# One pass over the exponentials for values and denominators, with a transfer between them

## The edit

`vblk` holds for each head 16 columns of values and 16 of ones, so one pass gives a head's sums in 16 rows and its denominators in the next 16. The two heads of a pair now take the two halves of the bank's columns instead of sharing rows. The logarithm takes all 128 rows of both halves (a scale and a bias by row turn the rows of sums into ln(1)), the exponential follows in place, and a transfer moves rows 16 to 127 of the reciprocals onto rows 0 to 111, so that they line up with the sums for the division. The projection's weights are spread over 128 rows with zeros between, in two parts, loaded by eight transfers instead of one, and the projection contracts twice. The order of the calls is changed on all engines.

```diff
-            pool.memset(C.vblk[q][:, :, :, :], 0.0).then_inc(set_up, 1)
-        pool.memset(C.oblk[:, :, :], 0.0).then_inc(set_up, 1)
...
+            pool.memset(C.vblk[q][:, :, :, :], 1.0).then_inc(set_up, 1)
...
+    def rows_of_ones():
+        dve.wait_ge(set_up, IDENT_READY)
+        by_half = C.ident[:, :].rearrange("p (g r) -> p g r", r=32)
+        for k in range(2):
+            dve.tensor_reduce(C.half_rows[:, k:k + 1], by_half[:, :, HD - HD * k:2 * HD - HD * k], AX.XY, ALU.add)\
+               .then_inc(rows_ready, 1)
+        for p in range(2):
+            dve.memset(C.oT[p][96:D, :, :], 0.0).then_inc(rows_ready, 1)
...
-    load(C.w_proj[:, :, :], of("proj_w").rearrange("l p n -> p l n"))
+    sp.wait_ge(C.set_up, PROJ_ZERO)
+    for a in range(HEADS):
+        g, j = a // 2, a % 2
+        load(C.w_proj[32 * g:32 * g + HD, :, j, :], of("proj_w")[:, HD * a:HD * a + HD, :].rearrange("l p n -> p l n"))
...
+    def over_to_values(i):
+        sp.wait_ge(rden_ready, i + 1)
+        if i >= 2:
+            sp.wait_ge(projected, i - 1)
+        else:
+            sp.wait_ge(M.rows_ready, 4)
+        sp.dma_start(oT[i % 2][0:LAST_SHARE, :, :], rden[HD:D, :, :]).then_inc(swapped, 16)
...
-        for j in range(2):
-            out = vblk[q4][:, :, j::2, HD * j:HD * j + HD]
...
+        dve.tensor_tensor(vblk[q4][:, :, :, 0:HD], av_bank[0:CP, v_cols].rearrange("p (c a d) -> p c a d", c=2, d=HD),
+                          C.b_v[:, l, :].rearrange("p (a d) -> p a d", d=HD).unsqueeze(1).broadcast_to([CP, 2, HEADS, HD]),
+                          ALU.add).then_inc(v_ready, 1)
...
-        dve.tensor_tensor(oT[p][:, :], pv_bank[:, 0:NTP], rden[:, :], ALU.mult).then_inc(o_ready, 1)
+        dve.wait_ge(swapped, 16 * i + 16)
+        share = oT[p][0:LAST_SHARE, :, :]
+        dve.tensor_tensor(share, pv_bank[0:LAST_SHARE, 0:2 * NTP].rearrange("p (j t) -> p j t", j=2), share, ALU.mult).then_inc(o_ready, 1)
...
-        act.activation(lden[:, :], pv_bank[:, NTP:2 * NTP], ACT.Ln).then_inc(logged, 1)
+        if i == 0:
+            act.wait_ge(M.rows_ready, 2)
+        if i >= 1:
+            act.wait_ge(swapped, 16 * i)
+        act.activation(rden[:, :, :], pv_bank[:, 0:2 * NTP].rearrange("p (j t) -> p j t", j=2), ACT.Ln,
+                       scale=C.half_rows[:, 0:1], bias=C.half_rows[:, 1:2]).then_inc(logged, 1)
         act.wait_ge(logged, i + 1)
-        if i >= 1:
-            act.wait_ge(o_ready, i)
-        act.activation(rden[:, :], lden[:, :], ACT.Exp, scale=-1.0).then_inc(rden_ready, 1)
+        act.activation(rden[:, :, :], rden[:, :, :], ACT.Exp, scale=-1.0).then_inc(rden_ready, 1)
...
         for j in range(2):
             for g in range(PAIRS):
-                lhs = vblk[q4][0:nk, c_, 2 * g + j, :] if what == 0 else oblk[0:nk, j, :]
-                mm = pe.matmul(pv_bank[32 * g:32 * g + 32, what * NTP:(what + 1) * NTP], lhs,
-                               E[c_][0:nk, g, j, :], start=(c_ == 0 and what == 0 and j == 0),
-                               stop=(c_ == 1 and j == 1), skip_group_check=True)
...
+                mm = pe.matmul(pv_bank[32 * g:32 * g + 32, j * NTP:(j + 1) * NTP], vblk[q4][0:nk, c_, 2 * g + j, :],
+                               E[c_][0:nk, g, j, :], start=(c_ == 0 and j == 0), stop=(c_ == 1 and j == 1),
+                               skip_group_check=True)
...
         for c_ in range(2):
-            mm = pe.matmul(out_bank[0:CP, c_ * D:(c_ + 1) * D], oT[p][:, c_ * CP:(c_ + 1) * CP],
-                           C.w_proj[:, l, :], start=True, stop=True)
+            for j in range(2):
+                mm = pe.matmul(out_bank[0:CP, c_ * D:(c_ + 1) * D], oT[p][:, j, c_ * CP:(c_ + 1) * CP],
+                               C.w_proj[:, l, j, :], start=(j == 0), stop=(j == 1))
...
                 L.store_guard(8)
+                L.over_to_values(7)
```

More of the change, by code:

```diff
@@ L430, in make_layer_weights @@
     C.by_column = sb("by_column", [D, 8, DEPTH])
+    C.half_rows = sb("half_rows", [D, 2])
+    C.oT = [sb(f"oT{p}", [D, 2, NTP]) for p in range(2)]
     C.b_v = sb("b_v", [CP, DEPTH, D])
@@ L486, in make_layers @@
     E = [ph.sb(f"E{c}", [CP, PAIRS, 2, NTP]) for c in range(2)]
-    lden, rden = ph.sb("lden", [D, NTP]), ph.sb("rden", [D, NTP])
-    oT = [ph.sb(f"oT{p}", [D, NTP]) for p in range(2)]
+    rden, oT = ph.sb("rden", [D, 2, NTP]), C.oT
     mid = [ph.sb(f"mid{p}", [128, 2, NTP]) for p in range(2)]
@@ L784, in scores_for_max, with values @@
         mm.then_inc(max_sum, 1)
-    def values(i, c_, what):
+    def values(i, c_):
         q4 = i % STACKS
[L788 to L795, removed]
+        pe.wait_ge(exped, 8 * i + 4 * c_ + 4)
+        if c_ == 0:
+            pe.wait_ge(v_ready, i + 1)
+            if i >= 1:
+                pe.wait_ge(o_ready, i)
         nk = KROWS[c_]
@@ L1813, in _ @@
                 L.low_parts(6)
-                L.maximum(5, 4)
-                L.values_with_bias(5)
-                for u in range(5, 8):
+                for u in range(4, 8):
                     L.maximum(5, u)
@@ L2195, in _ @@
                 L.first_scaled(6)
-                for u in range(2, 6):
-                    L.exponential(4, u)
+                L.exponential(4, 2)
+                L.exponential(4, 3)
                 L.high_parts(6)
+                L.exponential(4, 4)
+                L.exponential(4, 5)
+                L.second_scaled(3)
                 L.exponential(4, 6)
-                L.second_scaled(3)
+                L.exponential(4, 7)
                 L.hidden(3)
-                L.exponential(4, 7)
@@ L2203, in _ @@
                 L.guard(5)
                 L.one_over_denominators(4)
+                L.exponential(5, 0)
+                L.exponential(5, 1)
                 L.first_scaled(7)
-                for u in range(0, 4):
+                for u in range(2, 5):
                     L.exponential(5, u)
                 L.high_parts(7)
-                L.exponential(5, 4)
-                L.exponential(5, 5)
+                for u in range(5, 8):
+                    L.exponential(5, u)
                 L.second_scaled(4)
@@ L2223, in _ @@
                 L.second_scaled(5)
                 L.hidden(5)
-                L.exponential(6, 7)
                 L.guard(7)
-                L.round_first_experts()
                 L.one_over_denominators(6)
                 L.first_scaled(9)
-                for u in range(0, 4):
+                L.exponential(7, 0)
+                L.exponential(7, 1)
+                L.high_parts(9)
+                for u in range(2, 8):
                     L.exponential(7, u)
-                L.high_parts(9)
@@ L2233, in _ @@
-                L.exponential(7, 4)
-                L.exponential(7, 5)
                 L.second_scaled(6)
                 L.hidden(6)
-                L.exponential(7, 6)
-                L.exponential(7, 7)
                 L.guard(8)
-                L.round_second_experts()
                 L.one_over_denominators(7)
+                L.exponential(8, 0)
+                L.exponential(8, 1)
                 L.first_scaled(10)
-                for u in range(0, 5):
+                L.exponential(8, 2)
@@ L2244, in _ @@
+                L.exponential(8, 3)
+                L.high_parts(10)
+                for u in range(4, 8):
                     L.exponential(8, u)
-                L.high_parts(10)
-                for u in range(5, 8):
-                    L.exponential(8, u)
+                L.one_over_denominators(8)
                 L.guard(9)
@@ L2250, in _ @@
                 L.hidden(7)
-                L.one_over_denominators(8)
-                for u in range(0, 5):
-                    L.exponential(9, u)
+                L.exponential(9, 0)
+                L.exponential(9, 1)
+                L.round_first_experts()
+                L.exponential(9, 2)
+                L.exponential(9, 3)
                 L.first_scaled(11)
+                L.exponential(9, 4)
                 L.exponential(9, 5)
@@ L2257, in _ @@
                 L.exponential(9, 6)
+                L.exponential(9, 7)
                 L.second_scaled(8)
                 L.hidden(8)
-                L.exponential(9, 7)
                 L.guard(10)
                 L.one_over_denominators(9)
+                L.round_second_experts()
+                for u in range(0, 5):
+                    L.exponential(10, u)
                 L.first_scaled(12)
-                L.exponential(10, 0)
-                L.exponential(10, 1)
                 L.high_parts(12)
-                for u in range(2, 6):
+                for u in range(5, 8):
                     L.exponential(10, u)
@@ L2321, in _ @@
                 J.turned_rows(0)
-                for u in range(4, 7):
+                for u in range(4, 8):
                     L.exponential(15, u)
+                L.one_over_denominators(15)
                 L.second_scaled(14)
-                L.exponential(15, 7)
                 L.hidden(14)
                 J.copy_m(0)
```

(125 more changed lines are left out.)

1098 lines of the change are left out of this document (524 added, 574 removed).

## What the kernel has to compute

```python
h = concat([cls, patches @ conv_w + conv_b], 1) + pos_embed            # 197 tokens of 128
for i in range(4):                                                      # the layers
    y = layernorm(h, ln1_w[i], ln1_b[i])
    q, k, v = split_heads(y @ qkv_w[i] + qkv_b[i])                      # 8 heads of 16
    attn = softmax(einsum('bhnd,bhmd->bhnm', q, k) * 16 ** -0.5)
    o = einsum('bhnm,bhmd->bhnd', attn, v)                              # heads side by side: 128
    h = h + (o @ proj_w[i] + proj_b[i])
    h = h + gelu(layernorm(h, ln2_w[i], ln2_b[i]) @ fc1_w[i] + fc1_b[i]) @ fc2_w[i] + fc2_b[i]
h = concat([layernorm(h, norm_w, norm_b), tree_encoding(x_txt)], 1)     # 197 + 77 rows
h = h + joint_attention(_layernorm(h))
h = h + top2_of_8_experts(_layernorm(h))
```

## Where the time went without the edit

| what | before |
|---|---|
| median of 3 runs (lowest to highest) | 377.12 us (375.41 to 378.93) |
| the profiled execution's own time | 376.64 us |
| its span (slowest core) | 374.9 us, cores 371.0 to 374.9 |
| busy: TensorE, its weight loads | 326.2 us (87%), 270.5 us (72%) |
| busy: VectorE, ScalarE, GpSimd | 273.3 us (73%), 210.1 us (56%), 108.1 us (29%) |
| chain that ended last | PE 39%, DVE 18%, issue 12%, SPq 10%, DMA 8%, POOL 6%, ACT 6% |
| TensorE by 40 slices, tenths busy | 0389989999997978898798799998898999999995 |
| division (L643), starts in 100:240 | eleven, first at 107.3 us, last at 237.1 us |

### One profiled run, no edit

How to read it: one execution, slowest core, us unless ns; L and a number is a source line. 1 busy time by engine, 2 the same in 40 slices (tenths; PEclk the granted TensorE clock), 3 DMA queues, 4 the chain that set the end, 5 groups by cost and what they waited for, 6 DMA issues and landing times.

```text
span 374.9 us, 8335 instructions; the slowest of 8 cores (371.0 to 374.9 us)
## 1 busy us (share of the span) xinstructions
PE 326.2 (87%) x3007; PEld 270.5 (72%) x3007; DVE 273.3 (73%) x937; ACT 210.1 (56%) x431; POOL 108.1 (29%) x199
## 2 busy tenths in 40 slices
PE   0389989999997978898798799998898999999995
PEld 0388876767776867676677577776676799898994
DVE  8437536477875777767679767968867789999993
ACT  2116142468875878887577677785735234534341
POOL 8001002132321322133154433474863502010000
PEclk9999996699998999999899999999999999999998
DMA  5754552323243331211121122000000303030500
GB/s 102 137 87 93 157 164 70 112 76 115 63 137 113 74 90 40 67 46 35 55 68 33 35 68 68 1 3 2 1 2 1 122 1 122 2 122 2 151 16 17
DMA packets 31427, 25.00 MB, mean 67 GB/s; under 512 B 6154, under 2 KB 30067, under 8 KB 30873
## 3 DMA queue, kind: packets, MB, share of 16 engines
q1 hardware_dynamic: 30390, 23.88, 23.3%
q10 hardware_dynamic: 995, 0.58, 0.9%
HBM read 14.01 MB, written 0.60 MB: 39 GB/s over the span
## 4 chain that ended last, share of the span: by engine, by line
PE 39%; DVE 18%; issue 12%; SPq 10%; DMA 8%; POOL 6%; ACT 6%; DVEq 0%; POOLq 0%; ACTq 0%
PE bank L346 5%; PE bank L1456 5%; PE bank L1465 5%; DMA kst<-att_parts 5%; SPq L522 5%; PE bank L781 4%; PE bank L800 3%; PE bank L1216 3%; SPq L515 3%; PE bank L821 3%; PE bank L768 3%; DVE att_negm L589 2%; DVE att_xm L665 2%; SPq L146 2%; DMA emb_w<-in_L_tok_conv_w_dram 2%
## 5 line engine op out<-in xcount | busy, mean ns | idle before, releaser
L589 DVE TENSOR_REDUCE att_negm<-bank 99x2 f32<-99x394 f32 x128 | 68.6, 559 | 20.8 <-PE bank L781 20.1
L695 ACT ACTIVATE att_E<-bank 99x396 f32<-99x396 f32 (+1 forms) x128 | 58.8, 499 | 23.5 <-PE bank L768 21.5
L781 PE MATMUL bank<-kst,qst 112*99 112x198 f32 x256 | 50.8, 294 | 8.4 <-DMA kst<-att_parts 6.7
L768 PE MATMUL bank<-qst,kst 114*99 114x198 f32 (+1 forms) x256 | 47.0, 285 | 2.0 <-DMA qst<-att_gmax 1.5
L781 PEld LDWEIGHTS bank<-kst,qst 112*99 112x99 f32 x256 | 34.8, 174 | 18.1 <-DMA kst<-att_parts 8.8
L768 PEld LDWEIGHTS bank<-qst,kst 114*99 114x99 f32 (+1 forms) x256 | 33.1, 173 | 6.8 <-ACT att_E L695 2.6
L546 POOL TENSOR_TENSOR att_ve<-att_mv,eps 99x2 f32<-99x2 f32 x16 | 3.1, 195 | 100.8 <-DVE att_mv L603 100.8
L800 PE MATMUL bank<-att_E,vblk 98*32 98x198 f32 (+1 forms) x512 | 29.4, 349 | 1.7 <-ACT att_E L695 1.5
L800 PE MATMUL bank<-att_E,oblk 98*32 98x198 f32 (+1 forms) x512 | 29.2, 347 | 0.0
L346 PE MATMUL bank<-emb_w,emb_img 112*98 112x128 f32 x128 | 23.8, 348 | 5.8 <-DMA emb_w<-in_L_tok_conv_w_dram 5.6
L346 PEld LDWEIGHTS bank<-emb_w,emb_img 112*98 112x98 f32 x128 | 22.8, 265 | 6.2 <-DMA emb_w<-in_L_tok_conv_w_dram 5.7
(11 more groups left out here) (218 smaller groups left out, 812.9 us busy)
## 6 DMA issues: line engine op xcount, KB each, us to landing
qst<-att_parts SPq DMA_DIRECT2D x48, 99.0 KB, 2.8
kst<-att_parts SPq DMA_DIRECT2D x96, 49.5 KB, 2.3
tail_spread<-weights_dram SPq DMA_DIRECT2D x4, 1096.0 KB, 6.3
emb_img<-in_x_dram SPq DMA_DIRECT2D x12, 196.0 KB, 6.1
tail_ew<-in_L_ffn_w_dram SPq DMA_DIRECT2D x1, 1024.0 KB
tail_ew<-in_L_ffn_w_dram SPq DMA_DIRECT2D x2, 512.0 KB
layers_w_qkv<-in_L_tok_qkv_w_dram SPq DMA_DIRECT2D x1, 576.0 KB
layers_fc<-in_L_tok_fc_w_dram SPq DMA_DIRECT2D x1, 512.0 KB
```

The lines of the kernel that those rows point to most:

```text
L589: dve.tensor_reduce(negm[p][:, c_, g::PAIRS], src, AX.X, ALU.max, negate=True).then_inc(maxed, 1)
L695: act.activation(E[c_][0:nk, g, :, :], score_bank[u % 2][0:nk, 0:2 * NTP].rearrange("p (j t) -> p j t", j=2), ACT.Exp, scale=HD ** -0.5).t ...
L768: mm = pe.matmul(score_bank[u % 2][0:nk, j * NTP:(j + 1) * NTP], kst[q4][j][0:GUARD + 2, g, c_ * CP:c_ * CP + nk], qst[q4][0:GUARD + 2, g, :],
L781: mm = pe.matmul(max_bank[u % 2][0:CP, j * NTP:(j + 1) * NTP], qst[q4][0:GUARD, g, c_ * CP:(c_ + 1) * CP], kst[q4][j][0:GUARD, g, :], star ...
```

## On the chip

New time over old: 1.079, so slower.

The changed kernel takes 410.56 us (407.11 to 414.18, 4 runs) against 378.02 us for the kernel before on the same chip; the ratio is 1.079, with a 95% interval from 1.071 to 1.087. Two of the four runs were slow ones, which the ratio leaves out; the other two took 407.1 and 407.5 us. The forecast was 374 us, with a range from 363 to 387 us. The profiled execution took 407.11 us, its cores 397.5 to 405.3 us.

A forecast was written before the change was run, and what follows sets the result against it. TensorE throughput and the latency of the chain through the stacking transfers were both taken to bind. From 377 us, 9 gained, 5 lost to latency and 1 to the start gave 374 us, range 363 to 387 us.

The forecast's parts named there:

- The order: All engines: the new order hides part of the added latency, as the issuing queue idles before stacks; no cost counted.
- What bounds the layers: Four attention layers: TensorE busy about nine tenths of most slices, alternating with ten stacking transfers an item; throughput and latency bind.
- I count 9 of the 18 us as gained: TensorE in the layers: net 1.1 us an item freed, 18 us in all, of which 9 shorten the kernel.
- The second projection: TensorE's output projection contracts 128 rows twice: 7.7 us for eleven items doubles, 0.7 us an item added.
- The wider logarithm and exponential: ScalarE works on twice the columns: 331 + 370 ns before, about 0.4 us more in sum.
- 5 us lost to latency: Layers' chain: an item's sum comes 3.5 us later, 10 us over three crossings, partly hidden; 5 us counted.
- three crossings between layers: An item needs its own result of the layer before, four items earlier: 3 x 3.5 = 10 us if nothing gave way.
- The strongest way to the other side: Transfer paid in full at each crossing, bank held, TensorE's freed time becomes waiting: 386 us; slower by over 1%: 0.32.
- The start: Kernel start: seven more weight loads delay early stacks by up to 4 us, half hidden; 1 us counted as lost.

## Review

### Why the prediction was wrong

The main cause is the new order of the calls, which the prediction counted only as a help. With the old data flow kept (two passes, one projection), and so without any transfer, the new order alone takes 406.5 us (ratio 1.072, where the changed kernel has 1.079): about 27 of the 32.5 us. Each image then starts its next layer 60.7 us after the last one, not 51.4, and the division starts 4.1 us after the reciprocal is there, behind other items' work. Little of this is the clock's: at half speed, TensorE's 29.0 us at the lower clock in the layers, against 17.1 before, make 6 us at most of the 25.4 by which the layers grew.

The order came with the transfer between reciprocal and division, in engines that work through fixed orders. Put alone into the kernel before, with its order kept, the transfer takes the time from 380 to 425.3 us: VectorE waits for it 16 times, 41.8 us in all, and TensorE 33.2 us behind VectorE; the whole new data flow in the old order takes 457.8 us. In the changed kernel VectorE waits for it only 3 times, 3.6 us, and taking the transfer out gives back 6 us (404.9 us), hardly more than the noise. So the new order hides the transfer, and its price is more than the change could save. Whether another order hides it for less was not tried. In the changed kernel a layer's turn, from an image's first norm to the next layer's, is 59.2 us instead of 51.4; 4.5 of these 7.8 us lie between the sums and the start of the division. Why the other 3.3 us are lost was not taken apart.

Point by point:

- The order. The prediction said that the new order of the engines hides part of the latency, and put nothing for its price: this step failed, by 27 us.
- What bounds the layers. The prediction had throughput, TensorE's work, and latency both bind. In the new order the work did not show: with the transfer left out, the changed kernel takes 404.9 us, and the old data flow with 18 us more TensorE work 406.5, the same within the noise.
- "I count 9 of the 18 us as gained" (of TensorE's work, the pass over the ones less the second projection): this step failed too. By that rate of one half the pass alone, 29.2 us, should have given 14.6 us. Taken away alone with nothing added, it made the kernel slower, 384.0 us against 379.2 (ratio 1.021, 1.010 to 1.031). Without it TensorE's idle time in the layers grew from 23.6 to 41.4 us, its time at the lower clock from 20.7 to 44.8 us, and of 29 us of work only 11.3 us of busy time went. The lower clock can hold up to 12 us in the layers, more than was lost; its share was not isolated.
- The second projection, 0.7 us an item, was put down as 11 us off the saving, so 5.5 us by the rate of one half that the sum used. Measured alone it cost 6 us (385.2 us). This term was about right.
- The wider logarithm and exponential: 1.20 us together instead of 0.70, near the 0.4 us more of the forecast. Measured alone they cost nothing that can be told (379.9 us, ratio 1.004).
- 5 us lost to latency, three crossings between layers of 3.5 us each, half of it hidden by the new order. In the new order the transfer costs about 6 us, so this number came out near. Its count, once for each crossing, is not what happens without such an order: in the old one the transfer is waited for at every item, 16 times. And the number misses what the hiding costs: the turn is 7.8 us longer, and with (16 - 1) / 4 = 3.75 turns that is 29 us.
- The strongest way to the other side was that the transfer is paid in full at each crossing, so that TensorE's freed time turns into waiting, at 386 us. TensorE's idle time in the layers did grow, from 23.6 to 44.7 us, but not for the transfer, which VectorE waited for 3.6 us in all. With the measured 3.75 x 7.8 us in place of the 10 for the crossings this sum would have been 405.
- The start: 1 us lost was forecast for the seven more weight loads (half of the 4 us named would be 2). The first scores came 5.1 us earlier on the slowest core and 2.1 us on the median one, with the setup reordered as well; no run took this apart.
- The end: nothing was forecast. From the layers' end on the slowest core takes 112.0 us instead of 105.2, the median one 111.2 instead of 105.2. This goes with the clock: TensorE was at 1.2 GHz for 16.5 us there instead of 1.9, at half speed 7 us more, and the one core of the changed kernel that had only 3.4 us of it took 107.6 us.
- The clock was left out. TensorE spent 74.9 us at 1.2 GHz instead of 20.7 (median core), and in the layers 52.9 instead of 17.1, at half speed (52.9 - 17.1) / 2 = 18 us more of busy time, as much as the work taken away. That is why it is busy as long as before in the layers (206.1 and 203.5 us) with less to do. Matmuls put into the gaps brought these 52.9 us down to 17.1, and the kernel took 411.5 us, as long as without them; but they took TensorE's time themselves (15.7 us more busy). So the clock's own share of the changed kernel's loss in the layers stays open.

### What to carry to other kernels

Work on the busiest engine is worth removing only where that engine, and not a chain through other engines, ends the stage; before counting it, take the pass out alone and time it. Ask of every new transfer how many times it is waited for: in hand-ordered engines a delay is paid by every call behind the waiting one, once for each item, and an order that hides the wait may cost, in the length of the loop, more than the change can save: time the new order with the old data flow. When the same item comes back a layer later, write down the turn and see what stands between each two steps of it, the order's own slack included.

### What was not expected of the hardware

Taking work from TensorE lowered its clock: with the pass over the ones gone, the granted clock in the windows from 120 to 240 us was 0.83 to 0.89, where the kernel before had 0.94 to 1.00, and the mean over the span fell to 0.93 to 0.95 from 0.96 to 0.99. What the engine did before the clock fell, in the changed kernel, was to idle for 1 to 3 us, 14 times in the layers and 25.8 us in sum, against 8 times and 10.7 us in the kernel before; a gap of 2.67 us was followed by an input projection that took 1.57 us, where most take 0.85. A matmul's record in the output projection had a median of 388 ns in the changed kernel and 273 ns before.

The stretch behind the layers took 105 to 106 us on cores that had under 3 us at 1.2 GHz in it, and 110 to 116 us on those that had over 10 us.

A transfer of 173 KB between rows of SBUF landed 2.5 us after its issue, hardly later than those of 49.5 KB (2.3 us), and one of 99 KB took 2.0 us in the kernel before plus a transfer. The time to landing hardly went with the bytes.
